# A bias correction of sixteen scaled additions, moved from VectorE to GpSimd in two steps each

## What was changed

The sixteen steps `b2_sum += w2_q[c] * b1_over[c]`, one fused instruction each on VectorE, become two instructions each on GpSimd: a scaling into one of two buffers and an addition to `b2_sum`. They stand behind GpSimd's signs of W1 and ahead of its additions of b2, and each scaling waits for the quantisation of its chunk of W2. TensorE's wait ahead of the spreading is now for the sixteenth addition.

```diff
+        over = sb("over", [P, 2, D], F32)
...
-        b2_summed = sem("b2_summed")
+        over_scaled = sem("over_scaled")
+        over_added = sem("over_added")
...
+            def scale_over(c):
+
+                pool.wait_ge(w2_quant, c + 1)
+                if c >= 2:
+                    pool.wait_ge(over_added, c - 1)
+                nc.gpsimd.tensor_scalar(over[:, c % 2, :], w2_q[:, c, :], b1_over[:, c:c + 1], None,
+                                        ALU.mult).then_inc(over_scaled, 1)
+
+            def add_over(c):
+
+                pool.wait_ge(over_scaled, c + 1)
+                if c > 0:
+                    pool.wait_ge(over_added, c)
+                nc.gpsimd.tensor_tensor(b2_sum[:, :], b2_sum[:, :], over[:, c % 2, :], ALU.add).then_inc(over_added, 1)
+
+            pool.wait_ge(b1_capped, 1)
+            scale_over(0)
+            pool.wait_ge(b2_loaded, DMA)
+            for c in range(1, CF):
+                scale_over(c)
+                add_over(c - 1)
+            add_over(CF - 1)
...
             for c in range(CF):
                 hidden_rest(1, c)
 
-                if c > 0:
-                    after(b2_last)
-                else:
-                    dve.wait_ge(b2_loaded, DMA)
-                b2_step = nc.vector.scalar_tensor_tensor(b2_sum[:, :], w2_q[:, c, :], b1_over[:, c:c + 1], b2_sum[:, :],
-                                                         ALU.mult, ALU.add)
-                if c == CF - 1:
-                    b2_step.then_inc(b2_summed, 1)
-                else:
-                    b2_last = link(b2_step)
...
-                        pe.wait_ge(b2_summed, 1)
+                        pe.wait_ge(over_added, CF)
```

## The program it belongs to

```python
def _quantize(W):
    gamma = jnp.mean(jnp.abs(W))
    return jnp.clip(jnp.round(W / (gamma + EPS)), -1.0, 1.0)

x = x + xattn(ctx_1024, layernorm(x), conv_w, conv_b, 1024, 1024, 4)  # rolls a memory, compresses part by a strided convolution
z = layernorm(x)
h = relu(einsum('bsd,fd->bsf', z, _quantize(W1)) + b1)   # 512 -> 2048
x = x + einsum('bsf,df->bsd', h, _quantize(W2)) + b2     # 2048 -> 512
```

## Where the time went without the edit

| what | us |
|---|---|
| median of 3 runs (lowest, highest) | 151.89 (151.28, 153.02) |
| span of the profiled execution, slowest core | 147.8 |
| spans of the 8 cores | 146.3 to 147.8 |
| PE busy in the span | 130.4 (88%) |
| DVE busy | 104.7 (71%) |
| ACT busy | 85.5 (58%) |
| POOL busy | 43.4 (29%) |

### Profiler output for the unedited kernel

The page is one execution under the profiler, slowest core; times in us unless marked ns, Lnnn a source line. Parts: engine busy times, 40 slices in busy tenths (PEclk is TensorE's granted clock), DMA queues, the critical chain, the costliest instruction groups (busy, mean ns, idle before and its releaser), DMA issues.

```text
span 147.8 us, 1900 instructions; the slowest of 8 cores (146.3 to 147.8 us)
## 1 busy us (share of the span) xinstructions
PE 130.4 (88%) x691; PEld 65.6 (44%) x691; DVE 104.7 (71%) x209; ACT 85.5 (58%) x143; POOL 43.4 (29%) x35
## 2 busy tenths in 40 slices
PE   1004997899999999999999799999999999999993
PEld 1002795444444442444443454444444444444682
DVE  0669897997999948988889967777777748410110
ACT  4007776389999699979962738767777700000000
POOL 4039999999930000000000000000000000799000
PEclk9999999999999999999999999999999999999999
DMA  5999999999999920000000000000000000005702
GB/s 166 256 293 316 325 325 346 335 325 353 313 332 346 328 82 0 0 0 0 0 4 0 0 0 0 2 4 0 0 0 0 0 0 4 0 0 205 268 24 71
DMA packets 4954, 18.56 MB, mean 126 GB/s; under 512 B 561, under 2 KB 817, under 8 KB 4050
## 3 DMA queue, kind: packets, MB, share of 16 engines
q1 hardware_dynamic: 4946, 18.45, 38.1%
HBM read 16.35 MB, written 2.10 MB: 125 GB/s over the span
## 4 chain that ended last, share of the span: by engine, by line
PE 47%; ACT 17%; DVE 15%; POOL 9%; DMA 6%; issue 3%; SPq 1%; ACTq 0%; DVEq 0%
PE ph L754 22%; PE po L780 14%; POOL w_q L298 9%; DMA w_raw<-w 6%; ACT w_q L344 3%; ACT h L375 3%; ACT above L343 3%; PE po L858 3%; ACT h_parts L371 3%; ACT w_q L332 3%; DVE w_q L519 2%; DVE h_parts L531 2%; DVE bn L436 2%; DVE w_q L525 2%; DVE conv_sum L626 2%
## 5 line engine op out<-in xcount | busy, mean ns | idle before, releaser
L754 PE MATMUL ph<-xt_hi,w_q 128*128 128x512 f16 x128 | 48.5, 379 | 0.5 <-DVE w_q L519 0.5
L754 PE MATMUL ph<-xt_lo,w_q 128*128 128x512 f16 x128 | 48.5, 379 | 0.0
L298 POOL TENSOR_SCALAR w_q<-w_raw 128x512 f16<-128x512 f32 x16 | 32.0, 2032 | 7.6 <-DMA w_raw<-w 7.6
L371 ACT ACTIVATE h_parts<-ph,b_s 128x512 f16<-128x512 f32 x32 | 22.7, 708 | 12.9 <-PE ph L754 12.9
L304 POOL TENSOR_TENSOR x_rest<-x_rest,b_all 128x512 f32<-128x512 f32 x4 | 4.9, 1270 | 84.7 <-DVE b_all L692 84.7
L531 DVE TENSOR_TENSOR h_parts<-h,h_parts 128x512 f16<-128x512 f32 x32 | 22.1, 694 | 10.6 <-ACT h L375 10.6
L375 ACT ACTIVATE h<-ph,b_s 128x512 f32<-128x512 f32 x32 | 22.6, 706 | 0.0
L780 PE MATMUL po<-w_q,h_parts 128*128 128x512 f16 x96 | 21.1, 379 | 0.0
L754 PEld LDWEIGHTS ph<-xt_hi,w_q 128*128 128x128 f16 x128 | 12.5, 98 | 15.9 <-issue 1.2
L754 PEld LDWEIGHTS ph<-xt_lo,w_q 128*128 128x128 f16 x128 | 12.5, 98 | 14.8
L726 PE MATMUL ps<-ident 128*128 128x256 f16 x49 | 8.8, 340 | 10.7 <-DVE consts_chain L478 10.7
(11 more groups left out here) (81 smaller groups left out, 129.8 us busy)
## 6 DMA issues: line engine op xcount, KB each, us to landing
w_raw<-w SPq DMA_DIRECT2D x9, 512.0 KB, 12.7
w_raw<-conv_w SPq DMA_DIRECT2D x4, 1024.0 KB, 19.0
w_raw<-w SPq DMA_DIRECT2D x3, 1024.0 KB, 20.3
xs<-memory_rows SPq DMA_DIRECT2D x2, 512.0 KB, 20.6
x_rest<-x_rows SPq DMA_DIRECT2D x2, 512.0 KB, 22.6
out_rows<-consts_chain SPq DMA_DIRECT2D x4, 256.0 KB, 2.1
consts_chain<-chain_rest_rows SPq DMA_DIRECT2D x1, 768.0 KB, 7.4
out_rows<-x_rest SPq DMA_DIRECT2D x3, 256.0 KB, 2.5
```

The lines of the kernel that those rows point to most:

```text
L298: nc.gpsimd.tensor_scalar(w1_q[:, c, :], w1_raw[:, c, :], 0.0, SIGN_SIZE, ALU.is_ge, ALU.subtract).then_inc(w1_signs_made, 1)
L371: nc.scalar.activation(h_hi[:, c, :], z_bank(g, c)[:, :], ACT.Relu, bias=b1_s[:, c:c + 1], scale=size)
L754: last = nc.tensor.matmul(z_bank(g, c)[:, :], w1_q[:, c, k * P:(k + 1) * P], part[:, k, :], start=(k == 0 and part is xt_hi), stop=(k == C ...
```

## Timing with the edit

The changed kernel took 161.34 us (median of 4 runs, 160.71 to 162.37), against 152.22 us for the kernel before (median of 4 runs, 151.28 to 153.02). That is 9.1 us more.

What follows compares the result with a forecast made beforehand. It took TensorE to bound the kernel from 89.44 us to the end. Removal 0 us, GpSimd's correction 0 us and contention 0.3 us gave 152.2 us, no change within 1%, range 151.3 to 153.6 us.

Steps and rivals of the forecast that it cites:

- Taking VectorE's sixteen steps of b2's correction away: During the second group's first layer: removing 16 steps of 746 ns, 11.9 us in all, off the chain, is worth 0 us.
- A pair on GpSimd takes at most 3.31 us: GpSimd, idle about 42 to 126 us: scaling plus addition, 16 pairs 53 us, complete at about 111 us, costing 0 us.
- The strongest way to slower that it named: Before b2's spreading: pairs at 4.2 us, correction at 125 us, time 156 us; slower by over 1% had chance 0.18.
- What a busy GpSimd costs VectorE on the chain: VectorE's second-group normalisation, feeding TensorE until 89 us: a few slowed operations cost 0.2 to 0.5 us, taken as 0.3.
- the factor of 0.11 us: Slowdown per VectorE operation on the chain: one form took 859 ns while GpSimd worked, 748 ns while it rested.
- The count: VectorE operations on the chain, in the second group's normalisation, expected to suffer from a busy GpSimd: two to five.

## Afterwards

### Why the prediction was wrong

It said 152.2 us with a range of 151.3 to 153.6 us; the kernel took 161.34 us. Point by point:

- *Taking VectorE's sixteen steps of b2's correction away is worth nothing, since TensorE does not wait for VectorE there.* Right. With the steps removed and nothing put on GpSimd, the kernel took 0.997 of the time before (0.991 to 1.003).
- *A pair on GpSimd takes at most 3.31 us, and the correction is complete about 10 us before TensorE wants it.* Right in what it concluded, that TensorE does not wait for the correction, though 3.31 us was no upper bound: a pair took 3.40 us, as the two engines held each other up. The correction was complete at 114.21 us, 18 us before TensorE spread b2; 11.2 us of these came from the delay itself, and 6.8 us would have been left at the old time of 121.05 us. The strongest way to slower that it named, a correction that comes too late, did not happen.
- *What a busy GpSimd costs VectorE on the chain is two to five operations at 0.11 us each, 0.3 us.* This step failed, and it failed in both of its factors. In the 32 us in which VectorE quantises W2 and normalises the second group, 17 instructions were held up, not two to five, and by 0.65 us each on average, not 0.11: 11.1 us in all, of which 9.3 us reached TensorE. The forecast had named the right cause, a busy GpSimd beside VectorE, and gave it 0.3 us.

The main cause is that GpSimd's scalings and additions read SBUF just while VectorE quantises W2 and normalises the second group, and VectorE's instructions with two SBUF inputs (and the normalising tensor_scalar) that meet them stand still until GpSimd lets go. From the first quantised chunk to the last transposed row VectorE took 32.0 us before and 41.3 us after on all 8 cores. Three more runs isolate it. With each of GpSimd's 32 instructions replaced by one of 1.2 us that only writes SBUF, the kernel took 1.0% longer than before; with 32 that copy, of 1.25 us, 7.8% longer; and with eight of the sixteen pairs of scaling and addition, begun only after that stretch, 0.0%.

The Trainium skill, "SBUF — State Buffer", section "Who interferes with whom", says that a VectorE instruction with two SBUF inputs contends with a GpSimd instruction that reads SBUF and not with one that only writes it, and that a tensor_scalar can enter a mode in which it contends with GpSimd. By those two rules, the traces agree: 678 ns beside fills and 1026 ns beside copies for the first, 542 ns alone and 1161 ns beside fills for the second.

Why was the factor of 0.11 us so small? It compared the means of a form that reads a threshold from PSUM and two tensors from SBUF, in a stretch in which GpSimd ran one long operation of 2.03 us after another. That mean of nine, 859 ns, hides that six of the nine kept their 0.74 us and three took 1.09 us: 0.35 us for each that was held up, not 0.11. And all of GpSimd's work in that stretch was of instructions with one input (the signs of W1), while the change also adds additions, with two. In the changed kernel the eight VectorE instructions that met a scaling lost 0.15 to 0.45 us each, and the nine that met an addition 0.6 to 1.1 us, 8.2 of the 11.1 us; no row of the kernel before shows VectorE's two-input instructions beside such an addition. Two more rows of the window in which GpSimd worked, 13 to 40 us, would have warned that other forms pay too, and that a tiny instruction can pay more than its own length:

```profile
L484 DVE TENSOR_SCALAR xs<-consts_chain,mv,inv 128x512 f32<-128x512 f32 x4 | 2.5, 684 | 0.0
...
L463 DVE SCALAR_TENSOR_TENSOR nmr<-mv,inv 128x4 f32<-128x4 f32 x1 | 0.6, 560 | 0.0
```

While GpSimd rested, the first form took 542 ns and the second, of four elements for each partition, 128 ns.

The count was too small because only a few operations were thought to be on the chain. In the kernel before, from 50 us on, TensorE had one wait for VectorE, 0.8 us, at the end of that work. That wait showed that there was no slack: TensorE was already waiting for VectorE at the end of 32 us in which VectorE was 88% busy (28.04 of 32.00 us). So every delay in the whole stretch counts, less the 1.4 us in which VectorE had waited for ScalarE: 9.7 us, against 9.3 us measured.

TensorE's granted clock fell too, from the level of 2.4 GHz to that of 1.2 GHz for part of the time: the mean was 0.91 of full speed from 80 to 90 us and 0.75 from 90 to 100 us. It fell while TensorE stood idle for 4.6 us, waiting for VectorE; four matmuls that take 1.04 us at full clock took 1.89 us at 92.72 us. It is not a second cause: TensorE waited for VectorE again behind them, for 0.34 us up to 96.09 us, and from there on the same four take 1.04 us.

### What to carry to other kernels

An engine that is idle is not free work space if its instructions exclude those of the engine that sets the pace: before moving work from VectorE to GpSimd, list what VectorE runs in the same stretch, mark the instructions with two SBUF inputs, and ask whether TensorE waits at its end. Put the moved work beside instructions that read PSUM or one tensor (the normalising tensor_scalar excepted, which was held up here even by fills), or where VectorE itself waits: there half of the pairs cost nothing. And price such contention from single instructions, with the very kind that is to be added, not from means over a stretch.

### What the runs showed of the hardware

- A VectorE instruction of four elements for each partition took 1.16 us instead of 0.16 us, and ended 0.03 us after the GpSimd addition that it had met. The wait did not go by the size of the one that waited, but by what was left of the other.
- A GpSimd scaling of 128x512 is recorded with 1.56 to 2.33 us, but a small VectorE instruction that met it was through 0.70 us after its recorded start, while one that met an addition was held to the end of its 1.26 us. So the recorded length of a GpSimd instruction is not always the time for which it holds VectorE up. The Trainium skill, "Perfetto Trace Analysis", section "GPSIMD Engine Instruction", calls such a recorded span unreliable; by that, the trace agrees.
- When VectorE comes first, it is GpSimd that waits. In the changed kernel VectorE's subtractions of two SBUF tensors kept their 0.69 us from 103 to 114 us although GpSimd worked beside them, and it was GpSimd that was held up (additions of 1.26 us took up to 1.67 us). With half of the pairs begun only after the normalisation, subtractions that met an addition already begun took up to 1.70 us. Who is held up was settled by who came first, as far as these rows show.
